# Eight-core perceiver block: reversed keys with a small bias table, packed constants, unit 0's q and k stacked by selection matmuls, and a new order of steps

**Profiler page.** How to read it: one execution, slowest core, us unless ns; L and a number is a source line. 1 busy time by engine, 2 the same in 40 slices (tenths; PEclk the granted TensorE clock), 3 DMA queues, 4 the chain that set the end, 5 groups by cost and what they waited for, 6 DMA issues and landing times.

```text
span 265.3 us, 5645 instructions; the slowest of 8 cores (260.6 to 265.3 us)
## 1 busy us (share of the span) xinstructions
PE 203.3 (77%) x2201; PEld 141.2 (53%) x2201; DVE 180.6 (68%) x459; ACT 151.5 (57%) x368; POOL 91.9 (35%) x104
## 2 busy tenths in 40 slices
PE   0790342877578984848999989899899799989794
PEld 0260211655345553626577768666676574678383
DVE  0544452388388879898858979859999768745523
ACT  3444221899466994439977759768848526251120
POOL 5520420009937798436510001248024910101000
PEclk9997595679857999979999999999999999999999
DMA  5993999995670100640002540000000000000000
GB/s 165 215 302 66 241 208 337 265 337 165 185 245 1 42 0 22 170 130 5 0 2 69 151 121 4 2 21 0 2 2 0 2 21 2 2 2 0 20 2 20
DMA packets 17322, 23.55 MB, mean 89 GB/s; under 512 B 2152, under 2 KB 13840, under 8 KB 17296
## 3 DMA queue, kind: packets, MB, share of 16 engines
q1 hardware_dynamic: 17296, 23.20, 31.2%
HBM read 17.82 MB, written 4.33 MB: 83 GB/s over the span
## 4 chain that ended last, share of the span: by engine, by line
PE 31%; DVE 26%; ACT 12%; SPq 8%; issue 8%; DMA 7%; POOL 6%; DVEq 0%; ACTq 0%; POOLq 0%
SPq L483 5%; POOL a_len L1654 3%; PE ps_t L697 3%; DMA kst<-k_hbm 3%; DVE S L1313 3%; ACT S L1039 3%; PE ps_f L569 3%; DMA q_hbm<-qT 2%; PE ps_f L571 2%; PE ps_f L570 2%; PE ps_p L569 2%; PE ps_p L570 2%; PE ps_p L571 2%; PE ps_s L683 2%; DMA mask<-in_mask 2%
## 5 line engine op out<-in xcount | busy, mean ns | idle before, releaser
L1039 ACT ACTIVATE S<-S,x_nmx 128x256 f32<-128x256 f32 x64 | 32.2, 506 | 13.4 <-DVE x_nmx L1313 12.9
L1313 DVE CUSTOM_DVE_ANT_0 S<-ps_s,bias 128x256 f32<-128x256 f32 x64 | 24.9, 419 | 20.3 <-PE ps_s L683 15.0
L1654 POOL TENSOR_TENSOR a_len<-a_len,half 128x8 f32<-128x8 f32 x16 | 29.3, 1831 | 1.3
L683 PE MATMUL ps_s<-kst,qst 128*128 128x256 f16 x64 | 14.4, 313 | 16.2 <-DMA kst<-k_hbm 6.9
L697 PE MATMUL ps_t<-ident,S 128*128 128x128 f32 x128 | 22.7, 307 | 2.9 <-ACT pT L1055 2.5
L1055 ACT ACTIVATE pT<-ps_t 128x512 f32<-128x512 f32 x32 | 19.0, 594 | 3.9 <-PE ps_t L697 3.8
L697 PEld LDWEIGHTS ps_t<-ident,S 128*128 128x128 f32 x128 | 16.6, 158 | 6.9 <-issue 3.1
L1660 POOL TENSOR_TENSOR aN<-aS,a_sum 128x128 f32<-128x128 f32 x4 | 3.8, 938 | 41.6 <-DVE a_sum L1433 41.6
L683 PEld LDWEIGHTS ps_s<-kst,qst 128*128 128x128 f16 x64 | 5.9, 107 | 21.4 <-issue 12.6
L1397 DVE TENSOR_TENSOR a_raw<-a_raw,a_len 128x512 f32<-128x512 f32 x16 | 12.9, 808 | 3.6 <-POOL a_len L1654 3.4
L592 PE MATMUL ps_o<-wq 128*128 128x512 f16 x56 | 13.2, 379 | 0.7 <-ACT stage L1124 0.7
(11 more groups left out here) (317 smaller groups left out, 697.8 us busy)
## 6 DMA issues: line engine op xcount, KB each, us to landing
ctxT<-in_ctxT SPq DMA_DIRECT2D x4, 512.0 KB, 7.3
k_hbm<-kT SPq DMA_DIRECT2D x4, 512.0 KB, 5.7
kst<-k_hbm SPq DMA_DIRECT2D x4, 512.0 KB, 6.4
kst<-negm SPq DMA_DIRECT2D x4, 256.0 KB, 3.6
a_work<-in_a_wq SPq DMA_DIRECT2D x1, 1024.0 KB, 8.8
q_hbm<-qT SPq DMA_DIRECT2D x8, 128.0 KB, 4.2
bias<-table SPq DMA_DIRECT2D x4, 256.0 KB, 8.6
qst<-q_hbm SPq DMA_DIRECT2D x4, 256.0 KB, 4.5
```

The source lines that it names most:

```text
L683: last = mm(ps_s[:, t % 2 * TK:(t % 2 + 1) * TK], qst[:, pair, b, :], kst[:, pair, b, :], start=True, stop=True)
L1039: go(S[:, t % S_BUFS, :], S[:, t % S_BUFS, :], ACT.Exp, bias=x_nmx[:, t:t + 1], scale=-1.0, accum_out=x_sum[:, t:t + 1]).then_inc(sem["exp ...
L1313: nc.vector.tensor_tensor_reduce(out=S[:, t % S_BUFS, :], in0=ps_s[:, t % 2 * TK:(t % 2 + 1) * TK], in1=bias[:, pair, :], scale=-1.0, scal ...
L1654: tt(ln, ln, half[:, 0:8], ALU.pow).then_inc(sem["a_len"], 1)
```

**Starting point.**

- time, 3 runs: 266.77 us median (264.51 to 278.86)
- profiled execution: 265.3 us on the slowest core (260.6 to 265.3)
- granted TensorE clock, whole span: 0.916 to 0.935 by core
- busy of 265.3 us: PE 203.3, DVE 180.6, ACT 151.5, POOL 91.9 us
- DMA: 23.55 MB, mean 89 GB/s
- before the first scores matmul (43.6 us): PE busy: 17.3 us
- 75.3 to 130 us: PE busy, clock: 43.0 of 54.7 us, 0.91
- 130 to 230 us: PE busy, clock: 91.8 of 100 us, 1.00
- 230 to 265 us: PE busy, clock: 29.3 of 35 us, 1.00
- copy of 128x512 from PSUM by ScalarE (L1055): 594 ns

**Task.**

```python
def cross(src, dst, mask, Wq, Wk, Wv, Wo, rel_bias):       # src 64x256x256, dst = layernorm(x)
    q = (dst @ Wq.T).reshape(B, T_q, H, D_K)               # T_q 64, H 16, D_K 16
    k = (src @ Wk.T).reshape(B, T_k, H, D_K)               # T_k 256
    v = (src @ Wv.T).reshape(B, T_k, H, D_K)
    scores = jnp.einsum('bqhd,bkhd->bhqk', q, k)
    rel_pos = jnp.arange(T_k)[None, :] - jnp.arange(T_q)[:, None]
    scores = scores + rel_bias[:, _relative_position_bucket(rel_pos)][None]
    scores = jnp.where(mask, scores, -1000000000.0)
    out = jnp.einsum('bhqk,bkhd->bqhd', jax.nn.softmax(scores, axis=-1), v)
    return out.reshape(B, T_q, H * D_K) @ Wo.T
x = x + cross(ctx_1024, layernorm(x), mask, ...)
x = x + self_attention(layernorm(x), ...)
x = x + experts(layernorm(x), ...)
```

**Change tried.** The context and the mask are handed over with their keys in reverse order, so that a row of the bias begins one diagonal later for each later query, and one copy of the table (20 KB) takes the place of 32 (640 KB). The gather comes in two transfers for each of two halves. Nine of the small constants are packed on the host into one array with 128 rows, and two float16 ones into another; they are loaded later. Unit 0's q and k no longer go to DRAM and back: matmuls with a selected quarter of a float16 identity put the rows in place in PSUM, and ScalarE and VectorE copy twelve tiles from there. VectorE takes over the low half of unit 0's context from GpSimd. All lists of steps are written anew; SyncE's is shown, and of the others the first steps of TensorE.

```diff
-COPIES = 32
     sp="""
-    load_ctx.0 load.0 piece.0 load_rel piece.1 piece.2 piece.3 load_ident stack_mask.0 load.1 piece.4 load_ctx.1
-    store_table setup_consts stack_q_out.0 stack_k_out.0 gather_bias stack_q_in.0 stack_k_in.0 piece.8 load_pick
-    piece.5 piece.6 piece.7 piece.9 stack_q_out.1 stack_k_out.1 load_ctx.2 stack_mask.1 stack_q_in.1 stack_k_in.1
+    piece.1 load.0 load_rel piece.0 load_nullv load_ident load_ctx.0 piece.3 piece.2 load.1 store_table
+    stack_mask.0 load_ctx.1 gather_bias.0 piece.4 piece.5 gather_bias.1 piece.6 piece.9 load_pack piece.7
+    stack_k_out.1 stack_q_out.1 load_pick stack_mask.1 stack_k_in.1 stack_q_in.1 load.2 load_ctx.2 piece.10
...
     pe="""
-    setup_table x_k.0.0 x_turn.0 x_k.0.1 warm_up x_q.0 x_v.0.0 x_v.0.1 x_turn.1 x_q.1 x_k.1.0 null_turn x_k.1.1
-    x_scores.0.0 x_scores.0.1 x_turn_probs.0.0 x_scores.0.2 x_v.1.0 x_scores.0.3 x_turn_probs.0.1 x_scores.0.4
+    setup_table x_turn.0 x_k.0.0 x_q.0 x_k.0.1 x_sel_q.0 x_sel_k.0 x_sel_k.1 x_sel_q.1 x_sel_k.2 x_scores.0.0
+    x_sel_k.3 x_v.0.0 x_sel_q.2 x_v.0.1 x_scores.0.1 x_sel_k.4 x_turn.1 x_turn_probs.0.0 x_sel_k.5 warm_up
+    x_sel_q.3 x_sel_k.6 x_sel_k.7 x_turn_probs.0.1 x_scores.0.2 x_q.1 x_scores.0.3 x_k.1.0 x_scores.0.4 x_pv.0.0
...
-    r = np.arange(DIAGS) - (TQ - 1)
+    r = TK - 1 - np.arange(DIAGS)
...
+        def sel_target(m):
+            if m % 3 == 0:
+                return qst[0:MASK_ROW, 2 * m // 3:2 * m // 3 + 2].rearrange("p n b q -> p (n b q)")
+            return kst[0:MASK_ROW, m // 3 * 2 + m % 3 - 1].rearrange("p b k -> p (b k)")
...
             def store_table():
                 sp.wait_ge(sem["set_dve"], 1)
-                sp.dma_start(table_ap, reltab.unsqueeze(1).broadcast_to([XH, COPIES, DIAGS]))\
-                    .then_inc(sem["table_stored"], 16)
-            def setup_consts():
-                const(nulls[:], io["null_k"])
-                const(f_n[:], io["null_vT"])
...
-                const(alibi[:], io["c_alibi"])
-                assert const.n == N_CONST
+                sp.dma_start(table_ap, reltab).then_inc(sem["table_stored"], 16)
+            def load_pack():
+                sp.dma_start(pack[:], io["pack"]).then_inc(sem["consts"], 16)
...
-            def gather_bias():
-                sp.wait_ge(sem["table_stored"], 16)
-                for first in range(0, P, COPIES):
-                    h2, q = first // TQ, first % TQ
-                    src = bass.AP(table_ap.tensor, h2 * COPIES * DIAGS + TQ - 1 - q,
-                                  [[DIAGS - 1, COPIES], [2 * COPIES * DIAGS, XPAIRS], [1, TK]])
-                    sp.dma_start(bias[first:first + COPIES, :, :], src).then_inc(sem["table_loaded"], 16)
+            def gather_bias(n):
+                if n == 0:
+                    sp.wait_ge(sem["table_stored"], 16)
+                for h2 in range(2):
+                    src = bass.AP(table_ap.tensor, (XPAIRS * n + h2) * DIAGS, [[1, TQ], [2 * DIAGS, XPAIRS // 2], [1, TK]])
+                    sp.dma_start(bias[h2 * TQ:(h2 + 1) * TQ, XPAIRS // 2 * n:XPAIRS // 2 * (n + 1), :], src)\
+                        .then_inc(sem[f"table_loaded{n}"], 16)
...
+            def stacked(first, pair):
+                rows = id16[:].rearrange("p (r f) -> p f r", f=4)[:, pair % 4, :]
+                return lambda quarter, to, of: mm(
+                    ps_sel(first)[32 * quarter:32 * quarter + 32, to], rows, of, start=True, stop=True)
+            def x_sel_k(pair):
+                m = 3 * (pair // 2) + 1 + pair % 2
+                if pair % 4 == 0:
+                    pe.wait_ge(sem["k_copied"], pair // 4 + 1)
+                x_sel_wait(m)
+                select = stacked(m, pair)
+                for quarter, k in ((0, 0), (1, 0), (2, 1)):
+                    last = select(quarter, slice(0, BU * TK), kT[:, pair // 4, k].rearrange("p b k -> p (b k)"))
+                last.then_inc(sem["sel_done"], 1)
...
             def x_scores(u, m):
+                if u == 0 and m < 4:
+                    sel_copied(pe, 3 * m + 2)
                 if m == 0:
                     pe.wait_ge(sem["mask_stacked"], at("mask_stacked", u, 16))
-                    pe.wait_ge(sem["k_stacked"], at("k_stacked", u, 32))
-                    pe.wait_ge(sem["q_stacked"], at("q_stacked", u, 32))
                     if u == 0:
-                        pe.wait_ge(sem["half"], 3)
+                        pe.wait_ge(sem["half"], 2)
+                        pe.wait_ge(sem["set_dve"], 1)
                     else:
+                        pe.wait_ge(sem["k_stacked"], at("k_stacked", u - 1, 32))
+                        pe.wait_ge(sem["q_stacked"], at("q_stacked", u - 1, 32))
...
+            def x_copy_sel(m):
+                act.wait_ge(sem["sel_done"], m + 1)
+                to = sel_target(m)
+                go(to, ps_sel(m)[0:MASK_ROW, :], ACT.Copy).then_inc(sem["sel_act"], 1)
...
             def x_bias(u, t):
-                if u == 0 and t == 0:
-                    dve.wait_ge(sem["table_loaded"], 16 * (P // COPIES))
+                if u == 0 and t in (0, 4):
+                    dve.wait_ge(sem[f"table_loaded{t // 4}"], 32)
...
-        "ctxT": a["ctx_1024"].reshape(CORES, UNITS, BU, TK, KD, P).transpose(0, 1, 5, 4, 2, 3)
+        "ctxT": a["ctx_1024"][:, ::-1].reshape(CORES, UNITS, BU, TK, KD, P).transpose(0, 1, 5, 4, 2, 3)
```

More of the change, by code:

```diff
@@ L65 @@
+    stack_mask.0 load_ctx.1 gather_bias.0 piece.4 piece.5 gather_bias.1 piece.6 piece.9 load_pack piece.7
+    stack_k_out.1 stack_q_out.1 load_pick stack_mask.1 stack_k_in.1 stack_q_in.1 load.2 load_ctx.2 piece.10
+    load_ctx.3 piece.11 piece.8 load_alibi stack_q_out.2 stack_k_out.2 stack_q_in.2 stack_k_in.2 stack_mask.2
+    load.3 stack_q_out.3 stack_k_out.3 stack_mask.3 stack_k_in.3 stack_q_in.3 store.0 store.1 store.2 store.3
     """,
     pe="""
-    setup_table x_k.0.0 x_turn.0 x_k.0.1 warm_up x_q.0 x_v.0.0 x_v.0.1 x_turn.1 x_q.1 x_k.1.0 null_turn x_k.1.1
@@ L73 @@
[L73 to L77, removed]
@@ new lines @@
+    split_hi.4 x_exp.0.2 x_exp.0.3 x_copy_turned.1 x_split_ctx.1 x_copy_sel.8 x_copy_probs.0.0 split_hi.5
+    x_copy_sel.10 x_exp.0.4 x_spread_q.1 x_copy_probs.0.1 x_exp.0.5 x_exp.0.6 null_values_hi x_copy_k.1.0
+    x_exp.0.7 split_hi.6 x_exp.0.8 x_exp.0.9 x_copy_probs.0.2 x_copy_v.1.0 x_copy_k.1.1 x_copy_probs.0.3
+    x_exp.0.10 x_exp.0.11 x_copy_probs.0.4 x_exp.0.12 x_copy_probs.0.5 x_exp.0.13 x_exp.0.14 x_exp.0.15
+    split_hi.7 x_copy_probs.0.6 x_copy_v.1.1 x_copy_probs.0.7 x_copy_inv.0 null_keys x_copy_weights.0 x_merge.0
@@ new lines @@
+    x_exp.1.0 null_projected x_exp.1.1 x_exp.1.2 x_exp.1.3 x_copy_probs.1.0 a_copy_turned.0.0 x_exp.1.4
+    x_split_ctx.2 x_copy_probs.1.1 x_exp.1.5 a_copy_turned.0.1 a_copy_raw.0.0.0 x_copy_probs.1.2
+    a_copy_raw.0.0.1 x_exp.1.6 x_exp.1.7 a_copy_raw.0.1.0 x_exp.1.8 a_copy_raw.0.1.1 x_exp.1.9 x_exp.1.10
+    x_copy_probs.1.3 a_copy_v.0.0 a_copy_v.0.1 x_copy_probs.1.4 x_exp.1.11 x_copy_turned.2 x_copy_k.2.0
+    x_exp.1.12 x_exp.1.13 x_spread_q.2 x_copy_probs.1.5 x_exp.1.14 x_copy_probs.1.6 x_exp.1.15 x_copy_k.2.1
@@ new lines @@
+    x_copy_inv.1 x_copy_probs.1.7 a_spread.0.0 x_copy_weights.1 a_spread.0.1 x_merge.1 a_exp.0.0 x_copy_v.2.0
+    x_copy_v.2.1 a_copy_turned.1.0 split_hi.8 a_exp.0.1 x_split_ctx.3 a_copy_raw.1.0.0 a_copy_turned.1.1
+    x_exp.2.0 x_exp.2.1 a_copy_probs.0.0 x_exp.2.2 a_copy_probs.0.1 a_copy_nulls.0 a_copy_raw.1.0.1
+    a_copy_raw.1.1.0 a_copy_pv.0.0 a_copy_pv.0.1 x_exp.2.3 x_copy_probs.2.0 a_copy_raw.1.1.1 x_copy_probs.2.1
+    x_exp.2.4 x_exp.2.5 a_copy_v.1.0 a_copy_v.1.1 x_exp.2.6 x_copy_turned.3 x_copy_k.3.0 f_copy_turned.0
@@ new lines @@
+    x_exp.3.6 x_exp.3.7 a_copy_turned.2.0 a_copy_pv.1.0 f_split_hid.0.0 a_copy_turned.2.1 x_exp.3.8
+    x_copy_probs.3.2 a_copy_raw.2.0.0 x_exp.3.9 a_copy_pv.1.1 a_copy_raw.2.0.1 x_exp.3.10 x_copy_probs.3.3
+    a_copy_raw.2.1.0 x_exp.3.11 f_split_hid.0.1 x_copy_probs.3.4 a_copy_raw.2.1.1 x_exp.3.12 x_exp.3.13
+    x_copy_probs.3.5 x_exp.3.14 x_exp.3.15 f_copy_turned.1 x_copy_probs.3.6 x_copy_inv.3 f_exp.1
+    x_copy_probs.3.7 a_spread.2.0 x_copy_weights.3 a_spread.2.1 f_copy_z.1 x_merge.3 a_copy_v.2.0 a_copy_v.2.1
@@ new lines @@
+    f_relu.1.0 a_copy_turned.3.0 a_exp.2.0 a_exp.2.1 f_relu.1.1 a_copy_raw.3.0.0 a_copy_turned.3.1
+    a_copy_probs.2.0 a_copy_probs.2.1 a_copy_nulls.2 a_copy_raw.3.0.1 a_copy_raw.3.1.0 a_copy_pv.2.0
+    a_copy_pv.2.1 f_split_hid.1.0 f_split_hid.1.1 a_copy_raw.3.1.1 f_copy_turned.2 a_copy_v.3.0 f_exp.2
+    a_spread.3.0 a_spread.3.1 f_copy_z.2 a_copy_v.3.1 a_exp.3.0 f_relu.2.0 a_exp.3.1 a_copy_probs.3.0
+    a_copy_nulls.3 a_copy_probs.3.1 f_relu.2.1 f_split_hid.2.0 a_copy_pv.3.0 a_copy_pv.3.1 f_split_hid.2.1
@@ new lines @@
+    x_spread_q.0 x_split_k.0.0 x_copy_sel.1 x_copy_sel.3 x_bias.0.0 x_split_k.0.1 x_copy_sel.5 x_bias.0.1
+    x_stats.1 x_norm.1 x_bias.0.2 x_bias.0.3 split_lo.3 x_copy_sel.7 split_lo.4 x_copy_sel.9 x_copy_sel.11
```

(134 more changed lines are left out.)

259 lines of the change are left out of this document (111 added, 148 removed).

**Predicted.** The prediction took a long fixed start, the chain of waits before unit 0's scores, to hold the kernel: 265.3 us less 20 us for the earlier first bias plus 5 us given back, about 250 us, range 242 to 260.

**After the run.** New time over old: 0.9328, so faster.

The changed kernel takes 253.82 us (median of 6 runs, 247.34 to 261.38) against 266.86 us before. In some executions (three of these six), whatever the kernel, the cores of one die run at a lower granted clock and take some per cent longer; the ratio leaves those out, and the other three took 247.34 to 249.18 us. It is 0.9328, with a 95% interval of 0.9257 to 0.9398: 17.9 us of 266.9. The profiled execution of after has a span of 246.6 us (slowest of 8 cores, 241.1 to 246.6) against 265.3 us, 18.7 us less.

The account below looks back on a forecast made before the run.

Parts of the forecast that it names:

- What held the start: Before unit 0's scores: fifteen SyncE constant loads, then q's store and k's read back, put the first bias at 44.3 us.
- The first bias near 24.5 us: VectorE's first bias on unit 0, then gated by the table's store (about 5 us) and gather (8.6 us), comes 20 us earlier.
- The selection path: At unit 0's start, the path that replaces the DRAM round trip should be ready near 18 us, before the table.
- 15 us of selection matmuls if none overlap: In unit 0: 24 matmuls of 512 columns and 24 of 256, 0.43 us per 512; two thirds fall into the table wait.
- 5 us given back: Allowance around unit 0 for selection matmuls, twelve copies of about 0.6 us and unit 1's projections competing with unit 0's scores.
- Little difference later: From 75 us to the end TensorE is busy most of the time, and little difference was expected there.
- The rival: Unit 0's stage bound by DMA traffic at 254 GB/s: 267 us; no own chance, within 2% had 0.07, slower 0.04.

**Why the prediction was right.**

The main cause of the outcome is the earlier start of unit 0. Its softmax sums are complete at 49.2 us and not at 64.0 us (medians of the eight cores in one profiled execution each; 49.3 and 65.9 us on the slowest core), which is 14.8 of the 17.9 us by which the kernel is faster (6.7%, interval 6.0 to 7.4%). What follows hardly depends on when that moment falls: in the changed kernel and in six variants of it, the time from there to the end is 193.9 to 195.5 us as the median of the cores, whether the sums come at 49 or at 83 us.

About 3 us more come from behind the start. With the old lists the same stretch takes 198.7 us in the kernel before, and 198.7 and 201.8 us in two variants of it that issue the constants later. The granted clock doesn't explain it: over the 60 us behind the sums it is 0.89 in the kernel before and 0.90 in the changed one. Which of the changed steps brings them wasn't tried. Nor does any run have the new start under the old lists, so how much of the early start those would have carried to the end stays open.

Point by point:

- **What held the start.** I read fifteen constant loads on SyncE, then q's store and k's read back, as the chain that sets the first bias (VectorE's first step on unit 0's scores) at 44.3 us, with the table next behind it. That holds. In the changed kernel, with the round trip of q and k alone put back, 257.4 us; with the fifteen constant loads alone put back ahead of the bias gather, 258.8 us; with the table of 32 copies and its old gather alone put back, 257.8 us. By ratio these cost 8.6, 10.1 and 6.6 us of the gain of 17.9 us: they add to more than the whole, so the waits overlap, and with all of them in place one hides part of another. All three put back together, with a gather as fast as before, wasn't run.
- **The first bias near 24.5 us.** Measured 21.95 us, and 22.4 us of lead where I had 20. The 20 KB store left at 9.2 us (I had 10), landed in 4.3 us (about 5), and the first half of the gather took 7.6 us (8.6).
- **The selection path, which brings unit 0's q and k to their layout by matmul, near 18 us, six microseconds ahead of the table.** This step missed: unit 0's first scores matmul began at 21.30 us, 0.65 us ahead of its bias. The context lands at 10.90 us, and its split holds the key projection back to 13.4 us; k was ready only near 20 us. The sum didn't notice, as 21.3 is still ahead of the 24.5 us that I gave the table; but the two paths are level now: VectorE waited only 0.36 us for the table, and a faster one would have gained no more than that.
- **15 us of selection matmuls if none overlap, two thirds of them in the wait for the table.** This term was mis-sized, and it didn't matter: they show 4.2 us of busy time, and six of the twelve tiles were selected when the table landed. I took 0.43 us for 512 columns, at the half clock. The granted clock was 1.00 (14 to 22 us), and by their starts one projection matmul of 512 columns takes 0.22 us (18.41 to 18.63). Three selection matmuls of 512 columns, into three groups of 32 rows of PSUM, take the same 0.22 us together (20.09 to 20.31; timeline of after):

```profile
18.41 0.38 PE L583 MATMUL ps_p<-ctxS,wk 128*128 128x512 f16 x1
18.63 0.38 PE L584 MATMUL ps_p<-ctxS,wk 128*128 128x512 f16 x1
...
19.85 0.41 PE L686 MATMUL ps_t<-kT,id 128*32 128x512 f16 x3 [0.21 <-DVE kT L1388]
20.09 0.38 PE L686 MATMUL ps_a<-kT,id 128*32 128x512 f16 x3
20.31 0.39 PE L686 MATMUL ps_a<-qT,id 128*32 128x256 f16 x6
```

  The Trainium skill, in "TensorEngine Tiling (Array Packing)", section "Key Properties", says that different tiles of the array can execute weight loads and matmuls in parallel. Three column tiles in the time of one matmul, as in this trace, agree with that.
- **5 us given back.** Measured 3.7 us (22.4 at the first bias, 18.7 at the end). By unit 0's sums 5.8 us had been given back, and I had named unit 1's projections and the selection, which now run among its tiles: from first bias to sums it takes 27.3 us, and 21.5 us before. With the round trip put back, and so without the selection and with unit 1's projections in the wait, this stretch took 24.1 us: they account for about half. Some 2 us then came back, from the sums to the end (3 as the median of the cores).
- **Little difference later.** Right in the main: 199.4 and 197.3 us on the slowest core, 198.7 and 195.5 us as the median of the cores, so the new lists are worth some 3 us there that I put at nothing. That the lead seems to fall to 5.5 us at unit 1's sums goes with the order, as more of unit 0's self attention now stands before them (TensorE has been busy for 64.8 us by then, and for 56.9 us before). With round trip and constants put back and a slow gather, under the new lists, the first bias came at 60 us and the time was 281.8 us: the new lists recover nothing of a late start.
- **The rival, that the self attention's weights hold the engines at the same point as before, 267 us.** It didn't come about, but on the old lists it is real. The sum left out why: with the constants off that place in SyncE's queue, the first of the k and v weights is issued at 15.6 us and not at 38.2 us. In the kernel before, with the constants, and the null-key steps that use them, moved behind unit 0's q and k, the first bias came 7.8 us earlier and the kernel was 2.1% slower, 272.5 us: ScalarE waited 6.6 us for a weight amid unit 0's tiles. With three weights issued ahead of the constants too that wait was gone, but it took 267.5 us, as before: SyncE was busy with the constants until 47.0 us, and unit 1's q left only then. The change packs the constants into fewer transfers and also issues them later; which of the two takes the cost away wasn't tried apart.

The Trainium skill, in "DMA: Bandwidth & Descriptors", section "Queues, rings and completion order", says that SyncE has one ring on each DMA engine and that descriptors are consumed in ring order. The run with the three weights ahead fits: unit 1's q, in two stores of 128 KB right behind a weight of 1 MB that landed in 9.2 us, took up to 10.46 us, where unit 0's, issued at 18 us, took 2.9 us. It can't tell that order from traffic that is merely shared.

**What to carry to other kernels.**

Where a kernel spends a nearly fixed time behind its first unit, find what releases its first tile and then the next two things that would: here three waits lay close together, and each one left in place would have cost 7 to 10 of 18 us. Count an issuing queue as an engine: fifteen transfers of constants cost 8 to 14 us of SyncE, and moving them to two other places only moved the delay; packed into fewer and issued later, they are off the chain. Before counting an earlier start as gain, look what else the lists put among the first tiles, and whether that comes earlier too. And compare a stretch over all cores: on the slowest core alone the 3 us of the new lists showed as 2, and in one variant as less than 1.

**What the runs showed of the hardware that wasn't expected.**

A gather of 1 KB rows ran slowly from one arrangement of its source. With the heads 40 KB apart and all rows of a head within the same 1.3 KB, its stretch moved 71 GB/s in all, with the DMA engines 0.87 busy, and half of the bias was in place 14.7 us after the first issue. From a table with the heads 1.3 KB apart (216 GB/s) half took 8.3 us, and with each row in a copy of its own (222 GB/s) the whole took 11.2 us. The kernel differed by 4.5 to 5.5 points of the ratio. Neither feature is slow alone: the small table has the shared 1.3 KB, and the spread copies have the heads 40 KB apart. Only the two together were slow here; why isn't shown.
